# Features of x on partitions from a second load, layer-norm rows through DRAM, and k before q in step one

**Profile.** How to read it: one execution, slowest core, us unless ns; L and a number is a source line. 1 busy time by engine, 2 the same in 40 slices (tenths; PEclk the granted TensorE clock), 3 DMA queues, 4 the chain that set the end, 5 groups by cost and what they waited for, 6 DMA issues and landing times.

```text
span 381.3 us, 6234 instructions; the slowest of 8 cores (376.8 to 381.3 us)
## 1 busy us (share of the span) xinstructions
PE 370.5 (97%) x1974; PEld 316.6 (83%) x1974; DVE 278.6 (73%) x688; ACT 235.1 (62%) x563; POOL 155.0 (41%) x217
## 2 busy tenths in 40 slices
PE   6899999999999999999999999999999999999996
PEld 4577888998899897888889988888888888888885
DVE  4587868876987787547377779797877987589514
ACT  4444458887888867645568888987656343733410
POOL 1341324364446543422206543955555556160000
PEclk9899999999999999999999999999999999999999
DMA  7954544446545664343314556495167111002003
GB/s 176 329 134 112 132 87 109 98 113 168 164 108 148 174 157 123 83 110 84 83 31 110 164 140 161 96 247 162 28 176 231 37 29 28 2 0 83 29 0 111
DMA packets 29424, 43.40 MB, mean 114 GB/s; under 512 B 4176, under 2 KB 10576, under 8 KB 29392
## 3 DMA queue, kind: packets, MB, share of 16 engines
q1 hardware_dynamic: 29392, 43.01, 42.2%
HBM read 20.98 MB, written 5.24 MB: 69 GB/s over the span
## 4 chain that ended last, share of the span: by engine, by line
PE 77%; DVE 9%; DMA 5%; ACT 4%; issue 2%; SPq 1%; POOL 1%; DVEq 0%; POOLq 0%; ACTq 0%
PE job L585 16%; PE job L674 10%; PE score L682 9%; PE job L599 8%; PE out L682 8%; PE tr L631 7%; PE out L654 7%; PE score L617 4%; PE score L620 4%; DMA first_stage<-wv 2%; PE out L599 2%; DVE probs L970 2%; DVE pT L983 2%; DMA ring<-wq 2%; ACT probs L815 2%
## 5 line engine op out<-in xcount | busy, mean ns | idle before, releaser
L1184 POOL TENSOR_SCALAR probs<-probs,inv_sums 128x256 f32<-128x256 f32 (+1 forms) x128 | 67.8, 543 | 122.8 <-DVE inv_sums L977 122.8
L815 ACT ACTIVATE probs<-probs,neg_max 128x256 f32<-128x256 f32 (+1 forms) x128 | 70.7, 557 | 14.9 <-DVE neg_max L970 14.7
L970 DVE CUSTOM_DVE_ANT_0 probs<-score,band 128x256 f32<-128x256 f32 (+1 forms) x128 | 57.0, 482 | 2.8 <-PE score L620 2.0
L983 DVE TENSOR_TENSOR pT<-tr,pT 128x512 fp32r<-128x512 f32 (+1 forms) x96 | 53.1, 594 | 6.9 <-ACT pT L827 5.6
L585 PE MATMUL job<-ctxT,wqk 128*128 128x512 f32 x192 | 54.2, 419 | 1.8 <-ACT ctxT L801 1.3
L827 ACT ACTIVATE pT<-tr 128x512 fp32r<-128x512 f32 (+1 forms) x96 | 45.3, 520 | 14.7 <-PE tr L631 14.5
L585 PE MATMUL job<-xT,wqk 128*128 128x512 f32 x180 | 47.2, 399 | 0.0
L631 PE MATMUL tr<-ident,probs 128*128 128x128 f32 x320 | 43.6, 273 | 0.3 <-POOL probs L1184 0.3
L585 PEld LDWEIGHTS job<-ctxT,wqk 128*128 128x128 f32 x192 | 35.0, 196 | 9.4 <-ACT ctxT L801 1.9
L654 PE MATMUL out<-pT,v 128*128 128x256 f32 (+3 forms) x256 | 42.3, 308 | 0.0
L631 PEld LDWEIGHTS tr<-ident,probs 128*128 128x128 f32 x320 | 36.7, 140 | 3.7 <-DVE pT L983 1.0
(11 more groups left out here) (136 smaller groups left out, 624.0 us busy)
## 6 DMA issues: line engine op xcount, KB each, us to landing
k_twice<-k_hi SPq DMA_DIRECT2D x64, 128.0 KB, 3.2
q_stack<-q_parts SPq DMA_DIRECT2D x64, 128.0 KB, 2.3
heads<-out_sb SPq DMA_DIRECT2D x12, 256.0 KB, 4.1
heads_raw<-heads SPq DMA_DIRECT2D x8, 384.0 KB, 5.0
ring<-wk SPq DMA_DIRECT2D x9, 256.0 KB, 4.5
ring<-wq SPq DMA_DIRECT2D x9, 256.0 KB, 3.2
x<-x SPq DMA_DIRECT2D x8, 256.0 KB, 8.6
ring<-wo SPq DMA_DIRECT2D x8, 256.0 KB, 3.5
```

Of the source, the lines that this page charges most:

```text
L815: act.activation(probs[:, h, score_span(i)], probs[:, h, score_span(i)], ACT.Exp, bias=neg_max[:, c:c + 1], scale=-1.0, accum_out=sums[:, ...
L970: nc.vector.tensor_tensor_reduce(out=probs[:, h, score_span(i)], in0=score_ps[h][:, 0:n], in1=band[:, at_key:at_key + n], scale=-(HEAD ** ...
L983: dve.tensor_tensor(pT[:, h, LO, first:first + n, :], tr_ps[h][:, 0:n * P].rearrange("p (n m) -> p n m", m=P), pT[:, h, HI, first:first + ...
L1184: pool.tensor_scalar(probs[:, h, score_span(i)], probs[:, h, score_span(i)], inv_sums[:, c:c + 1], 1.0, ALU.mult, ALU.mult).then_inc(norme ...
```

**Timings so far.**

- time, median of 3: 381.54 us (381.12 to 381.75)
- span of the profiled execution: 381.3 us
- spans of the 8 cores: 376.8 to 381.3 us
- TensorE matmul busy: 370.5 us, 97%
- VectorE busy: 278.6 us, 73%
- ScalarE busy: 235.1 us, 62%
- GpSimd busy: 155.0 us, 41%
- VectorE, lower part of 128x512, mean of one in the start: 0.69 us
- VectorE, normalising a 128x512 tile of x, the same: 0.54 to 0.75 us
- share of the 16 DMA engines, 10 to 15 us: 1.03
- the same, 15 to 20 us: 0.98
- the same, 20 to 25 us: 0.74
- TensorE granted clock, 10 to 15 us: 0.93
- the same, 15 to 20 us: 0.73
- the same, from 20 us on: 1.00

**Reference program.**

```python
# x, ctx: (16, 512, 512); 16 heads of 64; keys within 128 positions of the query
q = layernorm(x) @ Wq
k = ctx @ Wk
v = ctx @ Wv
scores = where(|i - j| > 128, -inf, q k^T / 8)
x = x + tanh(g_xattn) * (softmax(scores) @ v) @ Wo
n = layernorm(x);  p = n shifted by one row
r = sigmoid((mu_r * n + (1 - mu_r) * p) @ W_r^T)
a = relu((mu_k * n + (1 - mu_k) * p) @ W_k^T) ** 2
x = x + tanh(g_ffn) * (r * (a @ W_v^T))
```

**Patch.** The host passes x a second time as x_t, with features on partitions. VectorE still takes the statistics from the tiles with positions on partitions. Mean and reciprocal root of all 512 positions are then stored to a DRAM tensor as two rows and loaded back into all 128 partitions, both on ScalarE's DMA queue. VectorE subtracts the mean row from all four feature tiles in one instruction and multiplies each tile by the root row, ScalarE makes the upper part and GpSimd the lower part. The turning of x on TensorE is gone. The start's list is in another order, and in step one k of step 2 is projected before q of step 2.

```diff
@@ -99,15 +99,12 @@
 def startup():
     out = [split("ctx", 0, 0), split("k", 0)] + [split("ctx", 0, d) for d in range(1, DT)]
     out += [split("v", 0, d) for d in range(DT)]
-    out += [job("k", 0), ("stats", 0, 0), job("v", 0, 0, 0), ("stats", 0, 1), ("apply", 0, 0), split("q", 0),
-            job("v", 0, 0, 1), ("apply", 0, 1), ("stats", 0, 2), ("stats", 0, 3), split("k", 1),
-            job("x", 0, 0), job("v", 0, 0, 2), ("apply", 0, 2), ("apply", 0, 3), split("ctx", 1, 0), job("x", 0, 1),
-            job("v", 0, 0, 3), job("x", 0, 2), job("x", 0, 3), split("ctx", 1, 1), job("k", 1),
-            split("ctx", 1, 2), job("q", 0), split("ctx", 1, 3), ("stats", 1, 0), split("q", 1), ("stats", 1, 1),
-            job("v", 1, 0, 0), ("apply", 1, 0), ("stats", 1, 2), job("v", 1, 0, 1), ("apply", 1, 1), ("stats", 1, 3),
-            job("q", 1), ("apply", 1, 2)]
-    out += [("scores", 0, 0), job("x", 1, 0), ("apply", 1, 3), job("x", 1, 1), job("v", 1, 0, 2), ("scores", 0, 1),
-            job("x", 1, 2), job("x", 1, 3), job("v", 1, 0, 3), ("scores", 0, 2)]
+    out += [("stats", 0), job("k", 0), job("v", 0, 0, 0), ("rows", 0, 0), split("k", 1), ("stats", 1), job("v", 0, 0, 1),
+            ("rows", 0, 1), job("v", 0, 0, 2), ("rows", 1, 0), split("ctx", 1, 0), split("ctx", 1, 1), split("ctx", 1, 2),
+            ("centre", 0), split("ctx", 1, 3), ("apply", 0, 0), ("apply", 0, 1), job("v", 0, 0, 3), ("apply", 0, 2), ("apply", 0, 3),
+            ("rows", 1, 1), split("q", 0), job("k", 1), job("v", 1, 0, 0), ("centre", 1), ("apply", 1, 0), ("apply", 1, 1), split("q", 1),
+            job("v", 1, 0, 1), ("apply", 1, 2), ("apply", 1, 3), job("q", 0), job("v", 1, 0, 2)]
+    out += [("scores", 0, 0), job("q", 1), ("scores", 0, 1), job("v", 1, 0, 3), ("scores", 0, 2)]
     return out
 
 
@@ -122,8 +119,9 @@
         ka, kb = (job("k", s + 1, half=h) for h in range(2))
         qa, qb = ([job("q", s + 2, half=h)] if s + 2 <= LAST else [] for h in range(2))
         if s == 1:
+            ka, kb = (job("q", 2, half=h) for h in range(2))
             qa, qb = (job("q", 3, half=h) for h in range(2))
-            return ([job("q", 2), ("scores", 0, TILES - 1), turn[0], ka, score[0], turn[1], kb, score[1]] + early
+            return ([job("k", 2), ("scores", 0, TILES - 1), turn[0], ka, score[0], turn[1], kb, score[1]] + early
                     + [turn[2], qa, score[2], qb, value[0], score[3], value[1]] + late)
 
         v = [job("v", s % BATCHES, 1, t) for t in range(TILES)] if s in (PAIRS, PAIRS + 1) else []
@@ -186,7 +184,7 @@
 
     after = {}
     ends = [n for n, u in enumerate(PLAN) if u[0] == "job" and u[2] != 0]
-    start = PLAN.index(job("k", 2, half=1))
+    start = PLAN.index(job("k", 2))
     for i, n in enumerate(ends):
         urgent = {"q": "turn", "k": "scores"}.get(PLAN[n][1][0])
@@ -279,9 +278,10 @@
             return t
 
         neg_max, sums, inv_sums = (small(n, [P, 2 * TILES]) for n in ("neg_max", "sums", "inv_sums"))
-        minus_half = small("minus_half", [P, 1])
+        minus_half = small("minus_half", [P, TILES])
         stats, mean_var = small("stats", [P, TILES, 6]), small("mean_var", [P, TILES, 2])
         var_eps, rstd = small("var_eps", [P, TILES]), small("rstd", [P, TILES])
+        x_mean_rstd = [small(f"x_mean_rstd{b}", [P, TILES, 2]) for b in range(BATCHES)]
         mu = {n: small(f"mu_{n}", [P, DT]) for n in "kr"}
         one_minus_mu = {n: small(f"one_minus_mu_{n}", [P, DT]) for n in "kr"}
         tanh_g = small("tanh_g", [P, 2])
@@ -293,8 +293,8 @@
 
         first_stage = at("first_stage", 144 * KB, [P, FIRST_STAGE, 512])
         second_x = at("second_x", 144 * KB, [P, TILES, D])
-        first_xn = at("first_xn", 164 * KB, [P, TILES, D])
-        second_xn = [at(f"second_xn{i}", o, [P, D]) for i, o in enumerate((174 * KB, OUT_SB, OUT_SB + N * 4))]
+        xt_raw = [at(f"xt_raw{b}", (40 + 16 * b) * KB, [P, DT, N]) for b in range(BATCHES)]
+        rows = [at("first_rows", 164 * KB, [P, 2, N]), at("second_rows", OUT_SB, [P, 2, N])]
 
         wo_p = [at("wo_first_parts", 80 * KB, [P, 2, PAIRS // 2, D], F32R),
@@ -573,7 +570,7 @@
                     if not first:
                         pe.wait_ge(*split_done(weights_for(name, s)))
                     if name == "q":
-                        pe.wait_ge(job_done, job_value(("x", b, TILES - 1)))
+                        pe.wait_ge(x_done, DT * (b + 1))
                 order = [(d, a, c) for d in range(DT) for a, c in PRODUCTS]
                 count = len(order)
@@ -433,6 +428,10 @@
                 for t in range(TILES):
                     sp.dma_start(x_tile(b, t), x[b, t]).then_inc(x_loaded[b][t], 16)
 
+            def load_xt(b):
+                for d in range(DT):
+                    sp.dma_start(xt_raw[b][:, d, :], x_t[b, d]).then_inc(xt_loaded[b], 16)
+
             def load_x_again():
                 sp.wait_ge(scored, TILES * (LAST + 1))
                 sp.wait_ge(heads_lo, TILES)
@@ -453,6 +452,8 @@
             def double_k(s):
 
                 sp.wait_ge(job_hi, job_value(("k", s)))
+                if s == 2:
+                    sp.wait_ge(scored, TILES)
                 for h in range(2):
                     for to in range(2):
@@ -480,16 +481,20 @@
             for c in range(9):
                 load_chunk(c)
             load_x(0)
-            for c in range(9, FIRST_STAGE + RING):
+            load_chunk(9)
+            load_x(1)
+            load_xt(0)
+            for c in range(10, FIRST_STAGE + RING):
                 load_chunk(c)
-            load_x(1)
             double_k(0)
             for n in "kr":
                 sp.dma_start(mu[n][:, :], mu_of[n]).then_inc(small_loaded, 16)
             for i, g in enumerate((g_attn, g_mix)):
                 sp.dma_start(tanh_g[:, i:i + 1], g.rearrange("(a n) -> a n", a=1).to_broadcast([P, 1])).then_inc(small_loaded, 16)
-            for c in range(FIRST_STAGE + RING, IN_START):
+            for c in range(FIRST_STAGE + RING, IN_START - 1):
                 load_chunk(c)
+            load_xt(1)
+            load_chunk(IN_START - 1)
             stack_q(0)
             double_k(1)
             stack_q(1)
@@ -500,12 +505,12 @@
             for c in loads.get(1, []):
                 load_chunk(c)
             for s in range(1, LAST + 2):
-                if s == 1:
-                    stack_q(2)
                 if s == LAST - 2:
                     load_heads(0, 0)
                 if s < LAST:
                     double_k(s + 1)
+                if s == 1:
+                    stack_q(2)
                 if s == LAST - 1:
                     for c in loads.get(s, []):
@@ -807,6 +802,21 @@
                     act.wait_ge(q_stacked if what[0] == "q" else k_doubled, 64 * what[1])
                 act.activation(dst[HI], bank, ACT.Copy).then_inc(job_hi, 1)
 
+            def store_rows(b):
+                act.wait_ge(rstd_ready, b + 1)
+                with nc.allow_non_contiguous_dma(reason="1024 elements of a row each"):
+                    for a in range(2):
+                        act.dma_start(ln_rows[b, a].rearrange("t p -> p t"), x_mean_rstd[b][:, :, a]).then_inc(rows_stored, 16)
+
+            def load_rows(b):
+                act.wait_ge(rows_stored, 32 * (b + 1))
+                act.dma_start(rows[b][:, :, :].rearrange("q a n -> q (a n)"),
+                              ln_rows[b:b + 1].rearrange("b a t p -> b (a t p)").to_broadcast([P, 2 * N])).then_inc(rows_loaded, 16)
+
+            def x_hi_part(b, d):
+                act.wait_ge(x_scaled, DT * b + d + 1)
@@ -944,24 +958,32 @@
                 else:
                     dve.tensor_tensor(dst[LO], bank, dst[HI].bitcast(F32), ALU.subtract).then_inc(job_done, 1)
 
-            def ln_stats(b, t):
-                n = 3 * (TILES * b + t)
-                dve.wait_ge(x_loaded[b][t], 16)
-                dve.bn_stats(stats[:, t, :], x_tile(b, t)).then_inc(ln_step, 1)
-                wait_alone(dve, ln_step, n + 1, dve_passed)
-                dve.bn_aggr(mean_var[:, t, :], stats[:, t, :]).then_inc(ln_step, 1)
-                dve.wait_ge(ln_step, n + 2)
-                dve.tensor_scalar(var_eps[:, t:t + 1], mean_var[:, t, 1:2], EPS, None, ALU.add).then_inc(ln_step, 1)
-
-            def ln_apply(b, t):
-                if (b, t) == (1, 3):
-                    dve.wait_ge(job_full, job_value(("x", 1, 0)))
-                dve.wait_ge(rstd_ready, TILES * b + t + 1)
-                dve.tensor_scalar(xn_tile(b, t), x_tile(b, t), mean_var[:, t, 0:1], rstd[:, t:t + 1],
-                                  ALU.subtract, ALU.mult).then_inc(x_normed, 1)
+            def ln_stats(b):
+                n = (2 * TILES + 1) * b
+                for t in range(TILES):
+                    dve.wait_ge(x_loaded[b][t], 16)
+                    dve.bn_stats(stats[:, t, :], x_tile(b, t)).then_inc(ln_step, 1)
+                wait_alone(dve, ln_step, n + TILES, dve_passed)
```

(62 more changed lines are left out.)

**Effect.** Slower: a run takes 13.9% more time than it did.

| | before | after |
|---|---|---|
| time, median | 381.58 us | 434.69 us |
| ratio | | 1.139 (95% interval 1.137 to 1.142) |
| span of the profiled execution | 381.3 us | 431.2 us |
| TensorE matmul busy | 370.5 us | 373.5 us |
| VectorE busy | 278.6 us | 279.6 us |

In some executions two or more cores run at a lower granted clock and the time is longer (404.2 us in one of six before, 448.3 us in one of six after); medians count such executions, ratios leave them out, and where they are most of a kernel's executions the others are given.

A forecast was written before the change was run, and what follows sets the result against it. The prediction took TensorE to bound the kernel, busy 97% of the span. First scores 5.8 us later, less 2.2 saved, plus about 0.5 for a clock dip: 4 us slower, 385.5 us, 380.0 to 389.0 in 8 cases of 10.

The forecast's parts named there:

- the path that was forecast: At the start: ScalarE makes q's upper part only behind the second batch's last scaled tile, so first scores start 5.8 us later.
- store and reload of the rows, 3 to 4 us a leg on full DMA engines: In the start, after first statistics near 19 us: the rows' trip to DRAM and back, landing near 27 us.
- The first scores wait for the second batch of x: Start: q's parts follow the second batch near 45 us, copies land near 49; first scores near 49, not 43.21.
- not at 37 as forecast: Start: centring, multiplications and GpSimd's lower parts let q's projection start near 37 us; TensorE would be ready near 34.6.
- The dip in the clock: After TensorE's idle ahead of the first scores: a lower clock costs about 0.5 us more.
- the forecast's gain: First 60 us: 32 transposes of normalised x removed from TensorE, 4.7 us, and some 0.7 us of waits beside them.

**Why the prediction was wrong.**

The forecast was 4 us slower (385.5 us, 380 to 389). It took 434.7 us: the direction was right, the size 13 times too small, and the time lies far outside the range. The direction was not luck alone, as the kernel is 20.8 us slower even without its main cost, in part by the path that was forecast; but nearly two thirds of the loss come from a step that the forecast priced at a few us.

**The main cause is the store of the two rows to DRAM in 4-byte pieces.** Each batch's mean and root rows go out as 1024 pieces of 4 bytes. The first batch's took 25.5 us from issue to landing. With these stores left out and all else as in the change, the kernel took 402.4 us: they cost 32.3 of the 53.1 us, to about 1 us. With the same data stored as 128 pieces of 32 bytes the store landed in about 7 us and the kernel took 410.7 us, in spite of a slower read of the rows on VectorE (3.84 and not 2.29 us for the centring). With 4-byte pieces laid side by side in DRAM it took 32.1 us, and the kernel 454.3 in a single execution. The pieces of the second pair of stores were all recorded within 2 us, and the stores landed some 12 us behind them, 18.6 us after issue: most of that time is not the engines' handling of the pieces.

**The step that failed: "store and reload of the rows, 3 to 4 us a leg on full DMA engines".** The store leg took 25.5 us, more than six times its price. The reload took 6.7 us on the first batch and 3.8 on the second. The price of the store came from no line of the trace before, which has no write in 4-byte pieces; the landing of large copies, 2.3 us, is no measure for one. The nearest lines there are two loads of one number into 128 partitions, in 128 pieces of 4 bytes each, issued at 18.5 and 19.0 us, when the DMA engines were 0.98 busy (KB each, us from issue to landing):

```profile
tanh_g<-g_attn SPq DMA_DIRECT2D x1, 0.5 KB, 6.6
tanh_g<-g_mix SPq DMA_DIRECT2D x1, 0.5 KB, 7.4
```

They already took about twice the 3 to 4 us of the forecast, with a quarter of the pieces of one store. A leg without a measured write behind it should have widened the range.

**What the forecast did not think of: the store also takes the others' time.** ScalarE's list had the reload close behind, so it stood 24.2 us, and behind it on the list stood the splitting of the context, for which TensorE then waited 20.7 us. Nothing on ScalarE waited for the second batch's stores until much later, but a 256 KB load of context issued 3 us behind it took 16.8 us, and TensorE waited another 14.0. With the stores made but not waited for, the kernel still took 431.6 us: issuing the next stores then held ScalarE for 19.7 us. From 24 to 36 us the engines moved 48 GB/s with the stores and 205 without, in part because fewer loads were issued; copies issued just ahead of the stores landed after 18.7 us and not after 13.3.

The Trainium skill, page "DMA: Bandwidth & Descriptors", section "Specifications", gives 512 bytes as the least transfer for full rate and says that below it the DMA engine reads, modifies and writes. The trace agrees that pieces under it can be far slower than their bytes: 4 KB in pieces of 4 bytes took 25.5 us. The pieces of 32 bytes lie under the limit too and landed in about 7 us. No run here shows a read behind such a write. The same skill, page "Perfetto Trace Analysis", section "DMA Instruction — HWDGE (DVE, Sync)", says that the semaphore is written only when the write is confirmed and that this can take surprisingly long for HBM. The trace agrees: no packet is recorded from 40 to 44 us, and the store counts as landed at 44.6; and the 1024 pieces of the second pair were recorded by 52 us, and the later of its stores landed near 64.

**The first scores wait for the second batch of x: right in kind, too small.** The forecast had them 5.8 us later. Without the stores they started at 57.97 us, 14.8 later than 43.21 (the slowest core of each kernel). TensorE stood 8.8 us there, because ScalarE made q's upper part only behind the last scaled tile. With the second batch put behind q's projection the idle was 2.25 us and the kernel 6 to 7 us faster, 395.5 us. q itself was late too: its projection started at 43.46 us, not at 37 as forecast. The chain that led to it began with the first context load of the second batch, now behind the second batch of x and the first of x_t, 2 MB in all, in SyncE's queue: it took 13.7 us, where it took 9.7 before and was issued 4.6 us earlier. The context was then split on the same engines ahead of x.

**The dip in the clock: 0.5 us was too little.** Without the stores, the 12 matmuls behind the idle took 4.47 us in the chain where 2.72 to 2.76 are usual, 1.7 us for one projection alone, at a granted clock of 0.50 from 55 to 60 us, which is 1.2 GHz. And from 30 to 40 us, behind idle stretches of TensorE, the granted clock was 0.62 to 0.70.

**The swap of k and q in step one had no term in the sum.** It puts two projections of q in a row, with one buffer for q's parts: ScalarE waits 4.1 us for the copies of the first. Undone, also without the stores, the kernel took 397.4 us against 402.4, in a single execution, and from step one on single cores gained 2.3 to 4.7 us.

**The gain was not measured by itself.** 4.7 us of transposes and their waits are gone from the trace, and nothing in the runs speaks against the forecast's gain; no kernel changed it alone. Without the stores, 6 to 7 us for the place of the second batch and 2 to 5 for the swap leave some 9 to 13 of the 20.8 us, if the two add up, which was not run. That the rest is the later context, the later q and the clock, less the gain, is read from the trace and was not run apart.

**What to carry to other kernels.**

Turning a column into a row by a DMA that writes each element by itself must be priced by its pieces, and from a line of a trace that shows such a write; here 1024 pieces of 4 bytes took as long as nine projections of 2.76 us. Ask of a slow transfer not only who waits for it but what stands behind it: on the list of the engine that waits, on the queue it was issued from, and on the engines that it shares. Lay such a store out so that what one partition holds leaves in one piece. Moving the wait alone helps little: with the store made and not waited for at all, the kernel still took 431.6 us of the 434.7.

**What the runs showed of the hardware.**

- Two stores to DRAM in 4-byte pieces, 1024 pieces in all, had landed 25.5 us after the second's issue with full DMA engines (20.4 to 25.5 us over the 8 cores of that execution). The next pair landed in 18.1 and 18.6 us on the slowest core, though all its pieces were recorded within 2 us; a load of 256 KB issued 3 us behind it took 16.8 us, and from 52 to 64 us the engines moved 2 to 30 GB/s though several large loads had been issued. Whether the number of pieces or their 4 bytes does it is open: the run with 32 bytes changed both. All 8 cores made these stores at about the same time; what one core alone would pay was not run.
- Their order in DRAM matters the other way than thought: neighbours from one partition, 32.1 us (26.5 to 32.1 over the cores); 512 bytes apart, 25.5 us. Each is from one execution.
- An engine that issues such a store while earlier ones are in flight can be held in the issue itself: 19.7 us on ScalarE for two, where two take 1.0 us else. On SyncE's queue, behind the second pair, one load's issue took 8.9 us.
